# LSTM input products of a segmented LSTM and GRU: all in wide groups, their sums kept in memory

### What is the reference?

```python
def lstm_step(carry, xw_t):                # xW = x @ Wx + b; Wx, Wh: 512 x 2048
    prev_h, prev_c = carry
    a = xw_t + prev_h @ Wh
    i, f, o = sigmoid(a[:, :H]), sigmoid(a[:, H:2*H]), sigmoid(a[:, 2*H:3*H])
    g = tanh(a[:, 3*H:])
    next_c = f * prev_c + i * g
    next_h = o * tanh(next_c)
x1 = x + lstm(x)
def gru_step(h, inp):                      # all weights 512 or 1024 x 512
    x_t, prop = inp
    z = sigmoid([x_t, h] @ Wz + bz)
    r = sigmoid([x_t, h] @ Wr + br)
    c = tanh([x_t, r * h] @ Wh + bh)
    h_new = (1 - z) * h + z * c
    h_next = where(prop, tanh(h_new @ Wp + bp), h_new)   # prop: each fourth step
out = x1 + gru(x1)
```

### What was edited?

All 64 LSTM input groups (16 blocks of four steps, four gates) are wide. Twelve are computed ahead of step 0, 40 within steps 0 to 17, and twelve in steps 17 to 31. Every group's sums are taken from PSUM by ScalarE, in real units with their own scale and bias, into one of four buffers and stored; each of the 104 steps reads its sums back. Wx pieces, Wh pieces and the first chunk of x have scales of their own, and the Wx pieces are loaded and prepared ahead of the Wh pieces. From step 18 on every step has the order that steps 63 and later had before. Steps 20 and later put the sums back into PSUM on ScalarE; earlier ones add them on VectorE.

```diff
+FIRST_CHUNK = 1
+FIRST_BLOCKS = (0, 1, 14, 15)
+SPLIT_ORDER = FIRST_BLOCKS + tuple(range(2, 14))
+GROUPS = [(s, k) for k in range(4) for s in (0, 1)] + [(s, k) for s in range(2, BLOCKS) for k in range(4)]
+FRONT = 52
+WIDE_BANKS = (4, 5, 6)
+HEAD_GROUPS = 12
+LATE_STEPS = (17, 18, 19, 20, 22, 23, 24, 26, 27, 28, 30, 31)
+STAGES = 4
...
+        def groups_at(i):
+            if i < GRU_LATE:
+                done = [HEAD_GROUPS + (FRONT - HEAD_GROUPS) * n // GRU_LATE for n in (i, i + 1)]
+                front = [*range(*done)]
+            else:
+                front = []
+            return front + [FRONT + n for n, step in enumerate(LATE_STEPS) if step == i]
...
+            load_x(FIRST_CHUNK)
             for k in range(4):
                 load(k)
+            for c in X_ORDER:
+                load_x(c)
+            for k in range(4):
                 load(4 + k)
...
+            def store_group(q):
+                s, k = GROUPS[q]
+                first = SPLIT_ORDER[s] * BLOCK
+                sp.wait_ge(wide_taken, q + 1)
+                sp.dma_start(by_step[:, first:first + BLOCK, k, :],
+                             staged[:, stage(q)].rearrange("p t n s -> p t (n s)")).then_inc(stored[stage(q)], 16)
+            def bring_back(i):
+                n = i % L
+                for q, (s, k) in enumerate(GROUPS):
+                    if SPLIT_ORDER[s] == n // BLOCK and i < L:
+                        sp.wait_ge(stored[stage(q)], 16 * stage_uses(q))
+                if i >= KEPT_RING:
+                    sp.wait_ge(gate_sum, 4 * (i - KEPT_RING + 1))
+                sp.dma_start(kept_at(i).rearrange("p g n s -> p (g n s)"),
+                             kept_store[:, n * KEPT:(n + 1) * KEPT]).then_inc(x_back[i % KEPT_RING], 16)
...
-            def lstm_x_products(i):
-                pe.wait_ge(x_ready, i - LSTM_ROUGH + 1)
-                for k, g in enumerate(LSTM_ORDER):
-                    pe.wait_ge(gate_sum, 4 * (i - 1) + k + 1)
...
-                    fast_product(g, lstm_x(g), x_parts[:, i % 2], True, lstm_keeps(i), False).then_inc(x_mm, 1)
...
+            for q in range(HEAD_GROUPS):
+                lstm_wide(q)
...
+            for i in range(GRU_LATE):
+                if i:
+                    lstm_h_products(i)
+                if i == SCALE_STEP:
+                    max_spread(GRU_WEIGHTS)
+                for q in groups_at(i):
+                    lstm_wide(q)
+            pe.wait_ge(wg_low, GRU_PIECES)
+            pe.wait_ge(gru_bias, 1)
+            gru_x_products(0, (R_, Z_))
+            for i in range(GRU_LATE, STEPS + 1):
+                for _ in lstm_at(i):
+                    lstm_h_products(i, (0, 1))
+                for g in gru_at(i):
+                    gru_x_products(g, (C_,))
+                for g in propagated_at(i):
+                    gru_p(g)
+                for _ in lstm_at(i):
+                    lstm_h_products(i, (2, 3))
                 for g in gru_at(i):
                     gru_rz(g)
+                for g in gru_at(i + 1):
+                    gru_x_products(g, (R_, Z_))
+                lstm_late(i)
                 for g in gru_at(i):
                     gru_c(g)
...
                 for m in range(N):
                     ins = nc.scalar.activation(
-                        shared[:, first:first + BLOCK, k, m, :],
-                        ps[:, 4 + k, m * WIDE_COLS:(m + 1) * WIDE_COLS].rearrange("p (t s) -> p t s", t=BLOCK),
-                        ACT.Identity, bias=bias[:, g * N + m:g * N + m + 1])
+                        staged[:, stage(q), :, m, :],
+                        ps[:, wide_bank(q), m * WIDE_COLS:(m + 1) * WIDE_COLS].rearrange("p (t s) -> p t s", t=BLOCK),
+                        ACT.Identity, scale=x_sum_back[:, own, k:k + 1], bias=bias_raw[:, g * N + m:g * N + m + 1])
...
             def put_back(i):
-                n = i - FIRST_KEPT
-                act.wait_ge(x_back[n % KEPT_RING], 16 * (n // KEPT_RING + 1))
+                act.wait_ge(x_back[i % KEPT_RING], 16 * (i // KEPT_RING + 1))
                 for k, g in enumerate(LSTM_ORDER):
                     act.wait_ge(gate_sum, 4 * (i - 1) + k + 1)
-                    nc.scalar.copy(slots(g)[:, 3], kept[:, n % KEPT_RING, k]).then_inc(x_kept, 1)
+                    nc.scalar.activation(slots(g)[:, 3], kept_at(i)[:, k], ACT.Identity,
+                                         scale=h_sum_scale[:, k:k + 1]).then_inc(x_kept, 1)
...
+            piece_spread(x_weights(0), 0)
+            x_scale(0)
+            for k in range(1, 4):
+                piece_spread(x_weights(k), k)
+                x_low(k - 1)
+                x_scale(k)
+            x_largest(X_ORDER[0])
+            x_low(3)
...
                 if lstm_rough(i):
-                    dve.wait_ge(wide_taken, i // BLOCK * 4 + k + 1)
+                    dve.wait_ge(x_back[i % KEPT_RING], 16 * (i // KEPT_RING + 1))
                     if i:
-                        v.tensor_tensor(pre[:, g], slots(g)[:, 1], x_sums(i)[:, k], ALU.add).then_inc(gate_sum, 1)
+                        v.scalar_tensor_tensor(out=pre[:, g], in0=slots(g)[:, 1], scalar=back[:, k:k + 1], in1=kept_at(i)[:, k],
+                                               op0=ALU.mult, op1=ALU.add).then_inc(gate_sum, 1)
```

More of the change, by code:

```diff
@@ L53, with x_weights, h_weights @@
 BLOCK = CHUNK
-WIDE = LSTM_ROUGH
-LEAD = 5
+BLOCKS = 2048 // SEGS // BLOCK
 WIDE_COLS = BLOCK * SEGS
[L59 to L62, removed]
+FIRST_CHUNK = 1
[7 more added lines that the diff above has]
+STAGES = 4
+X_FIRST, STATES, GRU_WEIGHTS = 0, 5, 10
+SCALES = 11
+def x_weights(k): return 1 + k
+def h_weights(k): return 6 + k
+SPREAD_AFTER = {3: 0, 4: 2, 5: 6, 6: 7, 7: 8, 8: 9, 9: 10}
+H_LOW_STEPS = {0: 2, 1: 3, 2: 0, 3: 1}
+MAX_STEPS = {0: 6, 1: 0, 2: 1, 3: 2, 4: 3, 5: 4, 6: 5}
+SCALE_STEP = 7
 HIGH_STEPS = {SCALE_STEP + 1 + j: j for j in range(GRU_PIECES)}
 LOW_STEPS = {SCALE_STEP + 2 + j: j for j in range(GRU_PIECES)}
-BIAS_STEP = LSTM_ROUGH - 4
-WIDE_SPLITS = {0: 2, 3: 3, 7: 4}
-X_ORDER = (1, 2, 3, 0)
+X_STEPS = {0: 3, 1: 0, 2: FIRST_CHUNK}
+LATE_SPLITS = {19: 14, 22: 15}
+X_ORDER = (2, 3, 0)
 EXPONENT = 0x7F800000
@@ L91, in segments_kernel @@
     STEPS = GRU_LATE + GRU_STEPS
-    FIRST_KEPT = LSTM_STEPS - LSTM_WARM
-    WARM_X = L - LSTM_WARM
-    assert LSTM_ROUGH % BLOCK == 0 and L % BLOCK == 0
+    assert LSTM_ROUGH % BLOCK == 0 and L == BLOCKS * BLOCK and GRU_LATE <= LSTM_ROUGH
     with ExitStack() as ctx:
@@ L175, in segments_kernel @@
         MAX_BANK = 7
-        loaded_small, state_scaled, x_scaled = sem("loaded_small"), sem("state_scaled"), sem("x_scaled")
+        loaded_small, first_scaled, state_scaled, x_scaled = (sem(n) for n in ("loaded_small", "first_scaled", "state_scaled", "x_scaled"))
         loaded_x = [sem(f"loaded_x{c}") for c in range(X_CHUNKS)]
@@ L275, in lstm_at, with groups_until, last_group, parts_of @@
             return [i] if i < LSTM_STEPS else []
-        def state_first(i):
-            return i + 1 >= FIRST_KEPT
         def propagated_at(i):
-            return [g for g in gru_at(i - 1) if gru_prop(g) and state_first(i - 1)]
+            return [g for g in gru_at(i - 1) if gru_prop(g)]
+        def groups_at(i):
[5 more added lines that the diff above has]
+            return front + [FRONT + n for n, step in enumerate(LATE_STEPS) if step == i]
+        def groups_until(i):
+            return max([HEAD_GROUPS - 1] + [q for n in range(i + 1) for q in groups_at(n)]) + 1
+        def last_group(s):
+            return max(q for q, group in enumerate(GROUPS) if group[0] == s)
+        def parts_of(s):
+            front = 4 * s < FRONT
+            return (front_parts if front else late_parts)[:, s % 2]
+        def stage(q):
+            return q % STAGES if q < FRONT else Y_STAGES[q % 2]
+        def stage_uses(q):
+            return sum(stage(n) == stage(q) for n in range(q + 1))
+        def stage_total(n):
+            return sum(stage(q) == n for q in range(len(GROUPS)))
+        def wide_bank(q):
+            return WIDE_BANKS[q % len(WIDE_BANKS)] if q < FRONT else gru_bank(P_)
+        def kept_at(i):
+            return kept[:, i % KEPT_RING]
+        def p_biased(g):
+            return g // CHUNK + 1 if g + GRU_LATE <= LATE_STEPS[-1] + CHUNK else p_biased(g - CHUNK)
         def state_before(g):
@@ L361, in _, with load_x @@
             chunk = L // X_CHUNKS
-            for c in range(X_CHUNKS):
+            def load_x(c):
                 sp.dma_start(xs[:, c * chunk:(c + 1) * chunk].rearrange("p l n s -> p (l n s)"),
@@ L375, in _ @@
                 load(LSTM_PIECES + j)
[L376 to L413, removed]
+            for q in range(8, HEAD_GROUPS):
+                store_group(q)
@@ new lines, in _ @@
+            for i in range(STEPS + 1):
+                if i + 3 < LSTM_STEPS:
+                    bring_back(i + 3)
+                for q in groups_at(i):
+                    store_group(q)
+                if i in (1, 2):
```

(235 more changed lines are left out.)

296 lines of the change are left out of this document (112 added, 184 removed).

### Where does the old version spend its time?

One profiled execution on the slowest core, in us unless ns is written; L12 is line 12 of the kernel. 1 busy time (PEld: TensorE's weight loads), 2 busy tenths in 40 slices (PEclk: granted clock), 3 DMA queues, 4 the chain that ended last, 5 costly groups with the idle time before them and its releaser, 6 DMA issues.

```text
span 1171.3 us, 76276 instructions; the slowest of 8 cores (1157.6 to 1171.3 us)
## 1 busy us (share of the span) xinstructions
PE 1081.2 (92%) x35287; PEld 1070.1 (91%) x35287; DVE 860.6 (73%) x2343; ACT 439.1 (37%) x1234; POOL 256.3 (22%) x573
## 2 busy tenths in 40 slices
PE   0499969999999999999999999999999999999994
PEld 0499969999999999999999999999999999999994
DVE  5987888877777765566655666687778887887784
ACT  2564863342333222222222222344444444444441
POOL 1010012112111212222222222222222222223221
PEclk9999979999999999999999999999999999999997
DMA  8742110000000010000000000011111111111100
GB/s 277 264 156 93 44 39 22 32 22 32 23 22 23 31 50 4 5 13 4 13 5 13 13 5 14 23 40 41 31 41 40 38 34 33 38 40 32 32 13 14
DMA packets 15015, 50.07 MB, mean 43 GB/s; under 512 B 1888, under 2 KB 1888, under 8 KB 11616
## 3 DMA queue, kind: packets, MB, share of 16 engines
q1 hardware_dynamic: 14688, 45.11, 11.7%
HBM read 30.43 MB, written 14.68 MB: 39 GB/s over the span
## 4 chain that ended last, share of the span: by engine, by line
PE 84%; DVE 9%; issue 3%; ACT 3%; DMA 1%; SPq 0%; DVEq 0%; ACTq 0%
PE ps L481 81%; PE ps L498 2%; DVE piece_max L1048 2%; DVE arena L1077 2%; DMA xs<-in_x 1%; ACT gates L726 1%; ACT arena L691 1%; DVE pre L1177 1%; DVE pre L1159 1%; DVE cell L1203 0%; ACT tanh_c L726 0%; ACT shared L719 0%; DVE prop_parts L1307 0%; DVE ps L1159 0%; DVE g_both L1159 0%
## 5 line engine op out<-in xcount | busy, mean ns | idle before, releaser
L481 PE MATMUL ps<-x_parts,arena 128*128 128x64 f16 (+1 forms) x13504 | 419.8, 192 | 7.6 <-issue 3.4
L481 PEld LDWEIGHTS ps<-x_parts,arena 128*128 128x128 f16 x13504 | 404.1, 98 | 10.6 <-issue 6.7
L481 PE MATMUL ps<-h_parts,arena 128*128 128x64 f16 (+1 forms) x11968 | 372.1, 191 | 10.1 <-DVE h_parts L1230 3.9
L481 PEld LDWEIGHTS ps<-h_parts,arena 128*128 128x128 f16 x11968 | 356.6, 98 | 12.9 <-issue 6.2
L1159 DVE TENSOR_REDUCE g_both<-ps 128x128 f32<-128x384 f32 (+1 forms) x286 | 153.5, 538 | 161.2 <-PE ps L481 157.8
L1159 DVE TENSOR_REDUCE pre<-ps 128x128 f32<-128x384 f32 x336 | 182.5, 553 | 41.7 <-PE ps L481 40.4
L726 ACT ACTIVATE gates<-pre,back_half 128x128 f32<-128x128 f32 x312 | 125.2, 401 | 226.9 <-DVE pre L1159 193.8
L726 ACT ACTIVATE g_both<-g_both,back_half 128x128 f32<-128x128 f32 x176 | 70.6, 402 | 300.3 <-DVE g_both L1159 300.3
L481 PE MATMUL ps<-g_parts,arena 128*128 128x64 f16 (+1 forms) x4592 | 149.6, 192 | 9.2 <-issue 4.2
L481 PEld LDWEIGHTS ps<-g_parts,arena 128*128 128x128 f16 x4592 | 140.2, 98 | 10.8 <-issue 5.1
L923 POOL TENSOR_TENSOR keep<-za,shared 128x128 f32<-128x128 f32 x66 | 32.1, 487 | 310.5 <-ACT za L774 310.5
(11 more groups left out here) (110 smaller groups left out, 913.7 us busy)
## 6 DMA issues: line engine op xcount, KB each, us to landing
arena<-in_weights SPq DMA_DIRECT2D x15, 1024.0 KB, 19.8
shared<-kept_store SPq DMA_DIRECT2D x40, 256.0 KB, 2.7
kept_store<-shared SPq DMA_DIRECT2D x5, 1024.0 KB, 4.1
kept_store<-shared SPq DMA_DIRECT2D x20, 256.0 KB, 2.4
xs<-in_x SPq DMA_DIRECT2D x4, 1024.0 KB, 11.8
out<-shared SPq DMA_DIRECT2D x16, 256.0 KB, 2.0
h_raw<-in_h SPq DMA_DIRECT2D x1, 2.0 KB, 1.7
bias_raw<-in_biases SPq DMA_DIRECT2D x1, 16.0 KB, 3.0
```

What stands on the lines that cost most here:

```text
L481: ins = mm(slots(b)[:, 1:1 + parts, m, :], part(piece, w)[:, n * D + m * P:n * D + (m + 1) * P], state[:, n, 0:parts, :], start=first and ...
```

### What were the times without the change?

| quantity | value |
|---|---|
| time, median of 3 runs | 1171.35 us (1170.5 to 1180.41) |
| profiled execution: span of the slowest core | 1171.3 us |
| spans of the 8 cores | 1157.6 to 1171.3 us |
| TensorE busy | 1081.2 us (92%) |
| VectorE busy | 860.6 us (73%) |
| ScalarE busy | 439.1 us (37%) |
| GpSimd busy | 256.3 us (22%) |
| chain that ended last, on TensorE | 84% |
| chain that ended last, on VectorE | 9% |
| input sums from memory, reads | 40 of 256 KB, 2.7 us each |
| input sums to memory, writes | 5 of 1024 KB, 20 of 256 KB |

### Did it help?

Run time went down by 1.5%.

The changed kernel took 1155.93 us, median of 4 runs (1153.79 to 1158.33), beside 1172.73 us before (median of 4); ratio 0.9845, 95% interval 0.981 to 0.9881. It is faster by about 17 us. 1125 us was predicted, with a range of 1103 to 1150. The profiled execution took 1158.33 us, its slowest core's span is 1156.6 us; the other seven are at 1143.9 to 1150.0 us.

What follows compares the result with a forecast made beforehand. TensorE was taken to bound the kernel from about 172 us on, standing idle only in front. Steps 32 to 63 at -114, the front at +72 and steps 20 to 31 at -4 us gave -46 us: 1125 us, range 1103 to 1150.

Steps and rivals of the forecast that it cites:

- the half microsecond a step: 40 groups within front steps and all 104 steps each lose about that, waiting for memory or PSUM banks: +72 us, 1197 us.
- The new order closes a few gaps there: -4 us: Steps 20 to 31: twelve wide groups replace twelve narrow products (3.58 against about 3.8 us) and gaps close, -4 us together.
- The GRU starts near 244 instead of 172 us: +72 us: Front: 32 more wide groups, first at about 23 us, delay the GRU's start from 172 to near 244 us, +72 us.
- 52 groups in front: Front: 32 more wide groups make 52 in all, at 3.58 us each, ahead of the GRU's start.
- some 8 us of gaps: Front: TensorE's gaps, some 8 us on top of 236 us, before the GRU starts near 244 us.
- Steps 32 to 63 lose 3.56 us each: -114 us: Middle steps, without input products, fall from 13.45 to the late steps' 9.89 us, -114 us in all.

### Why was the prediction right or wrong?

Right were the direction and the mechanism of the gain: TensorE bounds the kernel once it works without gaps, so moved work pays only where TensorE stood idle, and that is the start. The main cause of the 17 us is the early start. The changed kernel issues its first wide group (64 matmuls of 128 columns) at 22.42 us and keeps TensorE nearly full from there on; before, the first group stood at 38.73 us and the next ones were strung out until 62.82 us, since all of x was loaded and searched first and each next group waited for two more weight pieces. The first group before, in TensorE's timeline:

```profile
38.73 5.92 PE L498 MATMUL ps<-g_both,arena 128*128 128x128 f16 x64 [2.06 <-DVE arena L1077]
```

With nothing but the old order of the loads put back, the first group came 11.8 us later and the kernel took 1168.04 us instead of 1155.93: 12.1 of the 17 us. That the products are wide is not where the gain comes from. A group of 64 matmuls of 128 columns takes 3.58 us, the 128 matmuls of 64 columns with the same columns in all some 3.78 us (55.9 and 29.5 ns each), so 0.2 us less; but a step of the middle became only 3.5 us shorter (13.43 to 9.97), no more than the group costs in front.

The Trainium skill, in "TensorE: Matmul & The Clock Gate" ("Wait — 56ns, not 53.3ns?"), gives 55.6 ns from start to start for warm matmuls of 128 columns, of which about 2.5 ns are a fixed cost of each matmul. The 55.9 ns of the trace agree, and so does the small gain of halving the number of matmuls.

Right, too: the sums' trip through memory stays hidden, but for one wait near 50 us (below), and the half microsecond a step that it might have cost did not come. A front step with two groups is exactly its matmuls (8.75 us); a step from 32 on, which now reads its sums back, took 9.97 us, beside 9.93 us for the late steps before, which did so already.

Wrong was the size, 31 us too good. Steps are timed here from one LSTM cell instruction to another, as medians of the eight cores. Three terms of the sum missed, by 13.6, 11.0 and 6.6 us:

- "The new order closes a few gaps there: -4 us", for steps 18 to 31. They took 149.0 us against 139.4, so +9.6. This is the step that failed in kind, and the largest. It is larger than the 13.6 us show, since two of the twelve late groups lie outside this stretch, one before and one behind it. The order of the late steps was taken for better everywhere, because it holds TensorE at 98% where the GRU works on both halves of its numbers. In steps 18 to 29 the GRU computes with one half, its products are half as long, and they no longer cover VectorE's work on the LSTM gates, which stands ahead of the reading of r and z. TensorE waits 0.7 to 1.9 us for that reading in each of the nine steps from 18 to 28 that have a group, with the ready group parked behind the wait. Step 18 in the changed kernel: VectorE's cell instruction, its first reading, and TensorE's next input products.

```profile
251.89 0.29 DVE L1279 SCALAR_TENSOR_TENSOR cell<-v_,u 128x128 f32<-128x128 f32 x1
252.10 0.42 DVE L1241 TENSOR_REDUCE g_both<-ps 128x128 f32<-128x256 f32 x1
252.66 1.06 PE L551 MATMUL ps<-x_parts,arena 128*128 128x32 f16 x32 [0.86 <-DVE g_both L1241]
```

  The gaps bring a second cost: the granted clock was 0.89 to 0.94 over 250 to 370 us. In the trace's record of the clock every core has six to eight stretches of 3.4 us at the lower level (1.2 instead of 2.4 GHz) between the cell instructions of steps 18 and 31, one or two before the change, and a group caught in one took 5.36 us instead of 3.73. With the group moved ahead of the GRU's next input products for r and z, and so ahead of the wait, one line of TensorE's order, the steps took 127.4 us, five of the eight cores had no such stretch and none had more than two, and the kernel took 1136.24 us. With the old order put back in these steps they took 135.6 us and the kernel 1145.13 us.
- "The GRU starts near 244 instead of 172 us: +72 us". It was +83.0 at step 18. Most of the 11 us is a misread row: 171.91 us is where the chain's first long run of narrow products begins, not where the GRU begins. TensorE's timeline of the kernel before has the first GRU input products here:

```profile
160.15 1.89 PE L481 MATMUL ps<-h_parts,arena 128*128 128x32 f16 x64 [3.37 <-DVE h_parts L1230]
163.45 1.44 PE L481 MATMUL ps<-x_parts,arena 128*128 128x32 f16 x48 [1.41 <-DVE ps L1070]
```

  From 163.45 to the predicted 244 us it is 80.6 us. The rest is the end: the same products start at 248.05 us in the profiled core of the changed kernel, 4 us after the predicted 244. The sum has 52 groups in front, but the one in step 17 stands there too: 53 x 3.58 + 17 x 1.59 = 216.8 us from 22.42 us on. The gaps and slow matmuls took the other 8.8 us of the 225.6 us to 248.05, near the "some 8 us of gaps" of the prediction. 3.2 us of them are two groups (5.03 and 5.36 us instead of 3.58) in which a part of the matmuls stood 107 instead of 56 ns apart. 2.9 us are a wait of TensorE at 49 to 52 us: the first sums were issued to memory at 29.07 us and landed 21.16 us later, and ScalarE stood 10.5 us until their buffer was free.

```profile
50.32 4.29 ACT L775 ACTIVATE shared<-ps,bias_raw,x_sum_back 128x128 f32<-128x128 f32 x12 [10.51 <-DMA kept_store<-shared]
51.97 5.36 PE L573 MATMUL ps<-g_both,arena 128*128 128x128 f16 x64 [2.92 <-ACT shared L775]
```

  Ahead of that store SyncE had issued 13 MB of loads, the last at 15 us; the median of all 64 stores lands in 2.8 us. With the old order of the loads, where the first store came some 12 us later, ScalarE's longest wait for a store in front was 2.7 us, but no run moved the stores alone. The Trainium skill says in "DMA: Bandwidth & Descriptors" ("Queues, rings and completion order") that each DMA engine takes the descriptors of a ring in order; a store of 256 KB that takes 21.16 us behind a queue of loads agrees.
- "Steps 32 to 63 lose 3.56 us each: -114 us". From step 31 to step 63 it was -107.4. About 3.1 us of the difference is the last group, which falls into the first of these 32 steps (13.0 us instead of 9.9); the others took 9.97 us instead of the predicted 9.89.

The two larger misses, 13.6 and 11.0 us, make up 25 of the 31 us. What the clock took and what the waits took in steps 18 to 31 was not separated by a run of its own: over 120 us of them TensorE stood idle for 13.8 us and the clock took 10.2 us (each window's length times what its granted clock lacks to 1.00), and with the group moved ahead of the wait it was 7.3 and 3.6 us.

### What carries over to other kernels?

Moving work of the bounding engine gains what that engine stood idle at the destination; so find the first moment at which it can start, since there a microsecond at the start is a microsecond at the end. An order of work that is good where the steps are heavy need not be where they are light: check it in each stage, and put independent work ahead of a wait, not behind it. And a stage's start is read from the first instruction of its own, not from the first long piece of a chain.

### What did the runs show of the hardware?

- Short waits can cost twice. In windows of the changed kernel, steps 18 to 28, with TensorE idle for 2.7 to 4.5 us of 30, mostly in pieces of 1.2 to 1.9 us, the granted clock was 0.89 to 0.94. In three of the four windows of the run with the group moved, TensorE was idle for 1.1 to 1.9 us of 30, and the clock was 1.00 in two of them and 0.94 in the third; windows of 100 us among the late steps, with 1.6 to 3.4 us idle, were at 1.00. The windows alone don't say which of the gaps brings it down. Single longer stops went with it as well: with the old order back in steps 18 to 31, TensorE stopped three times for 3.6 to 4.1 us in the slowest core, and every core went to the lower level three times in these steps, for 3.4 or 6.8 us.
- A stop inside a wide group, with no wait that the profile shows, was 0.7 to 2.5 us in the run with the group moved ahead of the wait, and 3.48 us at 86.65 us in the kernel before. Its cause was not tried. One of them, in TensorE's timeline of the run with the group moved:

```profile
338.24 1.00 PE L573 MATMUL ps<-arena 128*128 128x128 f16 x15
341.77 4.52 PE L573 MATMUL ps<-arena 128*128 128x128 f16 x49 [2.53 <-issue]
```
